# Adding attention masks in PSUM on VectorE instead of by identity products on TensorE

**Profiler page.** How to read it: one execution, slowest core, us unless ns; L and a number is a source line. 1 busy time by engine, 2 the same in 40 slices (tenths; PEclk the granted TensorE clock), 3 DMA queues, 4 the chain that set the end, 5 groups by cost and what they waited for, 6 DMA issues and landing times.

```text
span 2414.8 us, 42966 instructions; the slowest of 8 cores (2391.0 to 2414.8 us)
## 1 busy us (share of the span) xinstructions
PE 2142.9 (89%) x13552; PEld 999.7 (41%) x13552; DVE 1434.5 (59%) x1989; ACT 1041.0 (43%) x1503; POOL 609.8 (25%) x544
## 2 busy tenths in 40 slices
PE   4999998888786566999999999999899899899876
PEld 2443333333233233554454454444445455454322
DVE  3434776666564656666665665666665666665445
ACT  2324766666563323444444343344345344443201
POOL 0000335444444434122212312312311321310100
PEclk9999999999897667999999999999999999999988
DMA  9415866656834127335224246466432433413796
GB/s 196 137 55 111 217 169 173 181 150 167 209 102 112 62 73 177 98 106 186 90 85 159 95 121 190 136 162 171 122 114 78 137 108 105 146 58 114 226 321 219
DMA packets 113078, 340.31 MB, mean 141 GB/s; under 512 B 12512, under 2 KB 23136, under 8 KB 112864
## 3 DMA queue, kind: packets, MB, share of 16 engines
q1 hardware_dynamic: 93168, 300.86, 39.8%
q0 software_dynamic: 19696, 36.70, 9.2%
HBM read 277.75 MB, written 79.69 MB: 148 GB/s over the span
## 4 chain that ended last, share of the span: by engine, by line
PE 75%; DMA 7%; DVE 7%; issue 6%; ACT 4%; POOL 1%; DVEq 0%; SPq 0%; ACTq 0%; POOLq 0%
PE psum L876 22%; PE psum L893 13%; PE psum L858 6%; PE psum L320 5%; PE psum L283 4%; PE psum L300 4%; PE psum L325 4%; PE psum L797 4%; PE psum L818 3%; DMA arena<-scr_c_w 2%; PE psum L276 2%; PE psum L968 2%; PE psum L309 2%; DMA arena<-x 2%; DMA scr_c_w<-arena 1%
## 5 line engine op out<-in xcount | busy, mean ns | idle before, releaser
L876 PE MATMUL psum<-arena 128*128 128x512 bf16 x2816 | 634.4, 384 | 21.8 <-DMA arena<-scr_c_w 21.8
L876 PEld LDWEIGHTS psum<-arena 128*128 128x128 bf16 x2816 | 275.7, 99 | 351.5 <-issue 39.8
L406 DVE TENSOR_SCALAR arena<-psum 128x1024 bf16<-128x1024 f32 x256 | 312.9, 1223 | 123.7 <-PE psum L300 119.3
L893 PE MATMUL psum<-arena 128*128 128x512 bf16 x1408 | 352.7, 389 | 16.4 <-DVE arena L1082 10.7
L494 ACT ACTIVATE arena<-psum 128x1024 bf16<-128x1024 f32 x256 | 259.6, 1021 | 167.2 <-PE psum L300 167.2
L1283 ACT ACTIVATE arena<-psum,arena 128x512 f32<-128x512 f32 x176 | 120.6, 685 | 460.4 <-PE psum L876 460.4
L1228 ACT ACTIVATE arena<-psum,arena 128x640 bf16<-128x640 f32 (+4 forms) x256 | 186.3, 728 | 301.7 <-DVE arena L1002 298.8
L1082 DVE SCALAR_TENSOR_TENSOR arena<-psum,arena 128x512 bf16<-128x512 f32 x176 | 131.4, 749 | 292.1 <-PE psum L876 208.1
L1049 DVE TENSOR_TENSOR arena<-arena,psum 128x512 f32<-128x512 f32 x256 | 175.6, 687 | 142.8 <-PE psum L893 141.3
L1002 DVE TENSOR_REDUCE arena<-psum 128x1 f32<-128x640 f32 (+4 forms) x256 | 189.1, 739 | 42.7 <-PE psum L803 29.1
L300 PE MATMUL psum<-arena 64*128 64x512 bf16 x1024 | 163.6, 389 | 37.0 <-ACT arena L494 23.5
(11 more groups left out here) (119 smaller groups left out, 2535.7 us busy)
## 6 DMA issues: line engine op xcount, KB each, us to landing
arena<-scr_c_w SPq DMA_DIRECT2D x176, 512.0 KB, 4.4
arena<-w_f SPq DMA_DIRECT2D x88, 512.0 KB, 6.9
scr_s_z<-arena SPq DMA_DIRECT2D x60, 512.0 KB, 2.9
arena<-scr_s_z SPq DMA_DIRECT2D x60, 512.0 KB, 5.3
scr_c_w<-arena SPq DMA_DIRECT2D x88, 256.0 KB, 4.9
arena<-x SPq DMA_DIRECT2D x32, 512.0 KB, 9.5
arena<-scr_s_xn SPq DMA_DIRECT2D x32, 512.0 KB, 4.4
scr_s_xn<-arena SPq DMA_DIRECT2D x16, 512.0 KB, 4.8
```

The lines of the kernel that those rows point to most:

```text
L406: e.tensor_scalar(self.ws[:, ns % 4, :], self.bank(2 * (u % 3), 2), 0.0, None, ALU.max).then_inc(sem("v_it"), 1)
L876: i = e.matmul(self.bank(b + 1 - side), self.w1[:, J % 3, side, k, :], self.hT[:, g % 2, k, :], start=(k == 0), stop=(k == KT - 1))
L893: i = e.matmul(self.bank(6 + k % 2), self.h4[:, (n - 1) % 2, j, (k // 2) * 128:(k // 2) * 128 + 128], self.w2[:, G_AT[grp] + j, (k % 2) * ...
```

**Starting point.**

| | before |
|---|---|
| time, median of two | 2419.43 us |
| profiled execution, its own time | 2416.4 us |
| its span (slowest core; cores 2391.0 to 2414.8) | 2414.8 us |
| TensorE busy | 2142.9 us (89%) |
| VectorE busy | 1434.5 us (59%) |
| ScalarE busy | 1041.0 us (43%) |
| GpSimd busy | 609.8 us (25%) |
| mean granted TensorE clock, slowest core | 0.946 |

**Computes.**

```python
# per layer, 8 heads of 64, WINDOW = 512, token i attends to tokens j
sim = einsum('bhwid,bhwjd->bhwij', q * 8.0, k)
mask = (i < j) | (i > j + WINDOW) | (j == -1)
sim = where(mask, -finfo.max, sim)
attn = softmax(sim, axis=-1)
out = einsum('bhwij,bhwjd->bhwid', attn, v)
x = x + out @ wo
h = layernorm(shift_token(x)) @ w1 + b1
a, g = split(h, 2)
x = x + (a * gelu(g)) @ w2 + b2
```

**Patch.** TensorE no longer adds the masks to the scores by products of the identity with them; VectorE adds them to the scores in PSUM, one addition of 128 x 128 for each masked key tile, waits for these additions, and then takes the row maximum. VectorE waits once for the masks' load.

```diff
 # scores(n, u), TensorE
-                e.matmul(b[:, o * 128:(o + run) * 128], q,
-                         self.fkT[64 * r:64 * r + 64, p, slot * 128:(slot + run) * 128],
-                         start=(o in (0, 4)), stop=False, tile_position=(64 * r, 0))
+                i = e.matmul(b[:, o * 128:(o + run) * 128], q,
+                             self.fkT[64 * r:64 * r + 64, p, slot * 128:(slot + run) * 128],
+                             start=(o in (0, 4)), stop=(o + run in (4, w)), tile_position=(64 * r, 0))
                 o += run
-            if w == 5:
-                e.matmul(b[:, 0:128], self.ident[:, 0:128], self.masks[:, 0:128], start=False, stop=True)
-            i = e.matmul(b[:, (w - 1) * 128:w * 128], self.ident[:, 0:128], self.masks[:, 128:256],
-                         start=False, stop=True)
             i.then_inc(sem("p_s"), 1)
 # row_max(n, u), VectorE
+            w, b = self.width(n), self.bank(2 * (u % 2), 2)
+            if w == 5:
+                own.done(e.tensor_tensor(b[:, 0:128], b[:, 0:128], self.masks[:, 0:128], ALU.add))
+            own.done(e.tensor_tensor(b[:, 128 * w - 128:128 * w], b[:, 128 * w - 128:128 * w],
+                                     self.masks[:, 128:256], ALU.add))
+            own.settle()
             e.tensor_reduce(self.nm[:, n % 2, u:u + 1], self.bank(2 * (u % 2), 2)[:, 0:128 * self.width(n)],
                             axis=AX.X, op=ALU.max, negate=True).then_inc(sem("v_mx"), 1)
 # ffn_vector, at its start
+        e.wait_ge(sem("d_msk"), 16)
```

**Effect.** New time over old: 1.0123, so slower.

The changed kernel took 2448.8 us, median of eight runs, against 2418.9 us, median of six, for the kernel before. The ratio is 1.0123, interval 1.011 to 1.0136: slower by 29.7 us (0.0123 x 2418.9), where 4 us were forecast, and outside the range of 2400 to 2446.

What follows compares the result with a forecast made beforehand. TensorE was taken to set the pace from tile 5 on, the loop from scores over maximum and exp before. 2419 + 10 - 7 - 2 + 5 = 2425 us, put at 2423 for absorbed waits; 2400 to 2446 eight times in ten.

Steps and rivals of the forecast that it cites:

- +10, -7, -2 and +5 us: Forecast changes: five-matmul tiles +10, six-matmul tiles -7, narrow layer-2 tiles -2, tiles 0 to 4 +5 us.
- VectorE gains 0.6 us a head: Work added on VectorE per head: two additions of about 0.29 us, overlapping a little, plus about 0.11 us settling.
- TensorE's products are worth 25 us: Removed mask products: 0.12 us a head over 184 heads, 22 us, plus some 3 us in narrow tiles.
- In tiles with pieces of five products 0.9 us are lost, 10 us in all: Five-matmul tiles: once-per-tile VectorE work has no room, exp reaches transposes late; 0.9 us a tile over 11 or 12.
- In tiles with pieces of six products 0.6 us a tile are kept, 7 us in all: Six-matmul tiles, where VectorE idled 0.69 us a head: some 0.6 us a tile of the saving stays, 7 us.
- In tiles 0 to 4 the longer loop costs 5 us: Before tile 5, the loop scores, maximum, exp, scores sets the pace; about 0.15 us more a head, 5 us.
- Narrow tiles give 2 us: Narrow tiles of the second layer were to save 2 us.
- The strongest way to the other side: the exp has over a microsecond to spare: Before the transposes: VectorE's lag stays within exp's slack, TensorE keeps most of its 25 us, giving 2400 us; no separate chance.

**Why the prediction was wrong.**

The main cause of the 29.7 us: in the first three and the last two of a tile's eight heads VectorE has its once-per-tile copies and normalisations besides, and 0.6 us more a head leaves it next to no pause. In a tile with pieces of five products (tile 12, taken as the example) eight pairs of additions put 8 x 0.59 = 4.7 us ahead of the tile's last maximum; idle time in the middle heads took up 2.7 us, and the maximum came 2.0 us later. Nothing lay between that maximum and TensorE's transposes to take it up, so the 11 such tiles lost 22.3 us of the 29.7. With both the products and the additions gone the kernel took 16.5 us less than before; with both in place 46 us more (ratio 1.0191). With the products kept and, in place of the additions, two instructions and a wait behind each maximum (0.75 us of VectorE a head, for which that head's exp does not wait) it took 37 us more (1.0154). With each piece's addition in the changed kernel halved, 0.27 us less of VectorE a head, the loss fell from 29.7 us to half of that (1.006). The longer way from a head's scores to its exp is the loop in tiles 0 to 4, which lost 5.0 us; in the other tiles it has a smaller share, which no run measured by itself.

The forecast's terms were +10, -7, -2 and +5 us; the same stretches gave +22.3, +1.5, +0.5 and +5.0, and all the rest of the kernel +0.7.

Point by point:

- **VectorE gains 0.6 us a head**: right. Two additions start 0.20 us apart, each takes 0.29 us, and the maximum starts 0.59 us after the first. The Trainium skill, "VectorE: DVE Perf Modes", section on the TRN2 errata, gives (N+151)/0.96 ns for an fp32 tensor_tensor add and states it for 512 and 2048 columns. Carried to 128 columns, that is an estimate of 291 ns, and the trace agrees with 291 and 293 ns.
- **TensorE's products are worth 25 us**: too much. Without products or additions the kernel gained 16.5 us, and a tile with pieces of five products shrank by 0.68 us, not 0.96. The gap of 0.12 us was read in the middle heads, where it holds (6.30 to 5.97 us over three heads); in a tile's first stretch, with the scores of four heads, only 0.20 of 0.48 us came back, where VectorE had been busy 6.68 of 7.25 us and TensorE, its products gone, idled for 0.21 us.
- **In tiles with pieces of five products 0.9 us are lost, 10 us in all**: this is the step that failed. The mechanism stood in the prediction, exp late for its transposes because the once-per-tile work had no room. The size was off by a factor of two: 1.97 us in tile 12, 22.3 us over the 11 tiles. The 0.9 us was put down without a working, beside figures of VectorE's work that make 8 x 2.0 + 1.9 = 17.9 us for a tile of 17.2. What that sum leaves out lies at its two ends. In tile 12 it is 0.29 us from the first scores to VectorE's first instruction, which is still one of the tile before (0.67 us up to the next one's start), and 2.50 us from the last maximum's start to the last transposes. That way has the maximum, the exp, and ScalarE's copy for the head before, 0.7 us, which follows the exp in program order, which the transposes wait for as well, and which the prediction does not name. The way took 2.51 us in the kernel before, so there never was any room. The Trainium skill, "PSUM — Partial Sum Buffer", section on engine and sequencer instructions, says that ScalarE's and VectorE's queues are strictly first in, first out; the trace shows it here, the copy starting 0.69 us after the exp although the transposes that it reads had ended 0.26 us before that exp began.
- **In tiles with pieces of six products 0.6 us a tile are kept, 7 us in all**: wrong in sign by the same step. Their last head had 0.4 us to spare and needed about a microsecond (the median of the last maximum, counted from the tile's first scores, went from 16.18 to 17.15 us); five of the 12 lost 0.5 to 0.8 us. The 12 together lost only 1.5 us, since four of them, whose heads had taken 21.1 to 21.4 us before against 18.8 to 19.1 in the quick ones, got shorter by 0.4 to 0.9 us. Why these four did was not looked into.
- **In tiles 0 to 4 the longer loop costs 5 us**: right, 5.0 us. **Narrow tiles give 2 us**: they gave nothing (+0.5 us).
- **The strongest way to the other side: the exp has over a microsecond to spare**: false where it matters. That slack, 1.3 us from the exp's end to the transposes, exists in the middle heads only (and is 0.7 us from the copy's end), and there TensorE did keep its saving (6.30 to 6.04 us).

What is not shown: how much of the loss the copy's 0.7 us at a tile's end stands for. With the copy put ahead of the exp the kernel got 14 us slower, since a new loop of 2.23 us a head then paced the middle heads; from the transposes of head 5 to those of head 7 tile 12 then took 4.46 us and not 4.56, for ScalarE has both to do there in either order.

**What to carry to other kernels.**

An engine's idle time per iteration, read in the middle of a loop, doesn't say what room there is at its ends, where once-per-tile work falls on the same engine; add up its whole list from the first to the last instruction that others wait for. Slack is to be measured to everything that the waiting instruction waits for, also to what merely stands behind the late one in program order. Here 0.12 us of TensorE's work became 0.6 us on an engine that was 59% busy over the span; that paid only in the middle heads, where that engine did have room.

**What the runs showed of the hardware that was not expected.**

Two independent 128-column additions in PSUM start 0.20 us apart, though each lasts 0.29 us in the record, while the maximum, which waits for both, starts 0.39 us after the second: in such a pair the wait for the end costs twice what another independent instruction does. With one addition of 256 columns (0.426 us) in place of the two, 0.06 us less in each of 192 uses, the kernel lost 9 us less.
